# A transformer block's last stages: banks from all eight, and one table for the order of the end

## What was changed

The tables `AT_LAST`, `AT_DELAYED` and `CLS_END` go, and with them the steps of the last pass. In their place `END` lists all its stages in one order; its first three entries stand at step 1 and all others at step 4 of that pass. Stages of that pass, but for `HU0 HU1 U1 NR`, take their bank from all eight; a first use of one of the five others waits for the attention's last use of it. The class rows' stages, which stood at steps 52 to 63, are spread between the token stages, and the layer norm of `CW` is two stages of its own: `CS` (statistics) and `CN` (normalisation). The arithmetic stays the same.

```diff
@@ -52,6 +52,8 @@
 K_PART = [0, 1, 0, 1, 2, 0]
 RH, RD = 8, 32
 RQ = 4
+SHARED, BANKS = 3, 8
+EARLY_END = ("HU0", "HU1", "U1", "NR")
 RANK, FF = 64, 1024
 FT = FF // P
 EPS = 1e-5
@@ -77,7 +79,7 @@
     "H5": 53, "H6": 53, "Q4": 53, "Q5": 53, "H7": 53, "Q6": 54, "Q7": 54, "V0": 56, "V1": 60, "SQ0": 10, "SK0": 12,
     "SQ1": 17, "SK1": 19, "LA": 11, "SS": 25, "GZ": 38, "LB": 43, "XS": 4,
 }
-BESIDE = ("XS", "SQ0", "SK0", "SQ1", "SK1", "LA", "SS", "GZ", "LB")
+BESIDE = ("CS", "CN", "XS", "SQ0", "SK0", "SQ1", "SK1", "LA", "SS", "GZ", "LB")
 FRONT_STAGES = ("FQ0", "FK0", "FQ1", "FK1", "FV0", "FV1", "XS", "SQ0", "SK0", "SQ1", "SK1")
 
 
@@ -85,24 +87,21 @@
     "FQ0": -13, "FK0": -11, "FQ1": -6, "FK1": -5, "FV0": 19, "FV1": 24, "SQ0": -8, "SK0": -7, "SQ1": -3, "SK1": -3,
     "XS": -19,
 }
-AT_LAST = {
-    "VT": 4, "OP0": 4, "OP1": 8, "HT": 12, "RQ0": 12, "RQ1": 12, "RK0": 12, "RK1": 12, "RV0": 15, "RV1": 16,
-    "KT0": 16, "KT1": 16, "KV0": 23, "KV1": 24, "A00": 28, "A01": 28, "Y00": 28, "A02": 28, "Y01": 28, "A03": 28,
-    "Y02": 29, "A10": 34, "Y03": 34, "A11": 34, "Y10": 34, "A12": 34, "Y11": 34, "A13": 34, "Y12": 34, "Y13": 34,
-    "GM": 35, "GV": 37, "WO0": 40, "WO1": 40, "HU": 47, "U1": 52, "H0": 53, "H1": 54, "H2": 54, "Q0": 54, "Q1": 54,
-    "H3": 54, "H4": 54, "Q2": 54, "Q3": 54, "H5": 54, "H6": 54, "Q4": 54, "Q5": 54, "H7": 54, "Q6": 56, "Q7": 56,
-    "V0": 57, "V1": 58, "LA": 10, "SS": 26, "GZ": 38, "LB": 45,
-}
-
-AT_DELAYED = {
-    "HU": 1, "U1": 1, "H0": 4, "H1": 4, "H2": 8, "Q0": 8, "Q1": 8, "H3": 8, "H4": 8, "Q2": 9, "Q3": 9, "H5": 9,
-    "H6": 34, "Q4": 34, "Q5": 34, "H7": 34, "Q6": 37, "Q7": 37, "V0": 39, "V1": 40,
-}
+END_FIRST = 4
+END = [
+    (B - 2, "HU0 HU1 U1"), (B * NG - 1, "NR"), (B - 2, "H0 H1"), (B - 1, "VT0 VT1"), (B - 2, "Q0"),
+    (B - 1, "OP0 OP1"), (B - 2, "H2 H3"), (B - 1, "LA"), (B - 2, "H4 Q1 Q2 Q3"), (B - 1, "HT0 HT1"), (B - 2, "H5"),
+    (B - 1, "RQ0 RK0 RV0 RQ1 RK1 RV1 KT0 KT1 KV0 KV1 SS A00 A01 Y00"),
+    (B - 1, "A02 Y01 Y02 A03 A10 Y03 Y10 A11 A12 Y11 A13 Y12 Y13 GM GV"), (B - 2, "H6 Q4 Q5 Q6"),
+    (B - 1, "GZ WO0 WO1 LB"), (B - 2, "H7 Q7"), (0, "CW CS"), (B - 1, "HU0 HU1"), (B - 2, "V0"), (0, "CN"),
+    (B - 1, "U1"), (B - 2, "V1"), (0, "CT"), (B - 1, "H0 H1 H2"), (0, "CU"), (B - 1, "H3 H4"), (0, "CH"),
+    (B - 1, "H5 H6 H7 Q0 Q1 Q2 Q3 Q4 Q5 Q6 Q7"), (0, "CQ"), (B - 1, "V0 V1"), (0, "CV"),
+]
+DELAYED = ("HU", "U1", "H0", "H1", "H2", "H3", "H4", "H5", "H6", "H7", "Q0", "Q1", "Q2", "Q3", "Q4", "Q5", "Q6", "Q7", "V0", "V1")
 
 PAIRS = ("VT", "HT", "HU")
 
 CLS_START = {"C0": 29, "C1": 34, "C2": 39, "C3": 41, "C4": 43}
-CLS_END = {"CW": 52, "CT": 53, "CU": 54, "CH": 55, "CQ": 56, "CV": 63}
 NR_LAG = 4
 MT_EARLY = 6
 
@@ -117,6 +116,9 @@
 
 def stages(it):
 
+    if it == B:
+        order = [(name, b) for b, names in END for name in names.split()]
+        return [(1 if i < 3 else END_FIRST, name, b) for i, (name, b) in enumerate(order)]
     out = []
     for t in range(STEPS):
         step = STEPS * it + t
@@ -129,17 +131,10 @@
             if front and step == AT_FIRST[name]:
                 out.append((t, name, 1))
             b = it + 1 if front else it - 1
-            if it == B and t == AT_DELAYED.get(name):
-                out += [(t, f"{name}{ft}", B - 2) for ft in range(KC)] if name in PAIRS else [(t, name, B - 2)]
-            if b == B - 2 and name in AT_DELAYED:
+            if not 0 <= b < B or (front and b == 1) or (b == B - 2 and name in DELAYED):
                 continue
-            at = (AT_LAST if b == B - 1 and not front else AT)[name]
-            if not 0 <= b < B or (front and b == 1):
-                continue
-            if at == t:
+            if AT[name] == t:
                 out += [(t, f"{name}{ft}", b) for ft in range(KC)] if name in PAIRS else [(t, name, b)]
-        if it == B:
-            out += [(t, name, 0) for name, at in CLS_END.items() if at == t]
         if (step + MT_EARLY) % GS == 0 and 0 <= (step + MT_EARLY) // GS < B * NG:
             out.append((t, "MT", (step + MT_EARLY) // GS))
     return out
@@ -153,12 +148,13 @@
 def banks():
 
 
-    order = [product_of(name, b) for it in range(-1, B + 1) for _, name, b in stages(it) if name not in BESIDE]
-    final = {key: i for i, key in enumerate(order)}
-    use, held, given_up, uses = {}, set(), [0] * 3, [0] * 3
-    for i, key in enumerate(order):
+    order = [(it, product_of(name, b)) for it in range(-1, B + 1) for _, name, b in stages(it) if name not in BESIDE]
+    final = {key: i for i, (_, key) in enumerate(order)}
+    use, held, given_up, uses = {}, set(), [0] * BANKS, [0] * BANKS
+    for i, (it, key) in enumerate(order):
         if key not in use:
-            bank = min((n for n in range(3) if n not in held), key=lambda n: given_up[n])
+            free = [n for n in range(BANKS if it == B and key[0] not in EARLY_END else SHARED) if n not in held]
+            bank = min(free, key=lambda n: given_up[n])
             use[key] = (bank, uses[bank])
             uses[bank] += 1
             held.add(bank)
@@ -306,12 +302,13 @@
         st_ps = ctx.enter_context(nc.psum_tensor("st_ps", [P, 2, S], F32))
         mx_ps = ctx.enter_context(nc.psum_tensor("mx_ps", [P, 2, S], F32))
         pv_ps = ctx.enter_context(nc.psum_tensor("pv_ps", [P, S], F32))
-        ps = [ctx.enter_context(nc.psum_tensor(f"ps{i}", [P, S], F32)) for i in range(3)]
+        ps = [ctx.enter_context(nc.psum_tensor(f"ps{i}", [P, S], F32))[:, :] for i in range(SHARED)]
+        ps += [mx_ps[:, 0, :], mx_ps[:, 1, :], st_ps[:, 0, :], st_ps[:, 1, :], pv_ps[:, :]]
 
         front_in, small_in, wv_in, rest_in, cls_in = sem("front_in"), sem("small_in"), sem("wv_in"), sem("rest_in"), sem("cls_in")
         x_in, x_high, x_low = sem("x_in"), sem("x_high"), sem("x_low")
-        full = [sem(f"full{i}") for i in range(3)]
-        drained = [sem(f"drained{i}") for i in range(3)]
+        full = [sem(f"full{i}") for i in range(BANKS)]
+        drained = [sem(f"drained{i}") for i in range(BANKS)]
         max_full, max_done = sem("max_full"), sem("max_done")
         st_full, exp_done = sem("st_full"), sem("exp_done")
         pv_done, o_ready = sem("pv_done"), sem("o_ready")
@@ -350,6 +347,8 @@
             i, n = use[key]
             if n:
                 pe.wait_ge(drained[i], n)
+            elif i >= SHARED:
+                pe.wait_ge((max_done, max_done, exp_done, exp_done, o_ready)[i - SHARED], B * NG if i == BANKS - 1 else B * STEPS)
 
         def inc_full(ins, key):
             ins.then_inc(full[use[key][0]], 1)
@@ -1093,9 +1092,11 @@
                     wait_full(dve, key)
                     dve.wait_ge(cls_in, 32)
                     inc_drained(nc.vector.tensor_tensor(crow_end[:, 3, :], bank(key)[0:B, 0:D], clsrow_end, ALU.add), key)
-                    wait_drained(dve, key)
+                elif name == "CS":
+                    wait_drained(dve, ("CW", 0))
                     dve.wait_ge(c_hn, 1)
                     row_stats(crow_end[:, 3, :], B)
+                elif name == "CN":
                     row_norm(crow_end[:, 3, :], crow_end[:, 0, :], B, 2)
                 elif name == "CT":
                     wait_full(dve, key)
@@ -1229,7 +1230,7 @@
                         pool.wait_ge(ln_done, QT * (2 * b + 2))
                         bb = repeat(w("b2").rearrange("p (a n) -> p a n", a=1), 1, QT)
                         nc.gpsimd.tensor_tensor(tails[b].h[:, :, :], tails[b].h[:, :, :], bb, ALU.add).then_inc(hb_done, 1)
-                    elif name == "CW":
+                    elif name == "CS":
                         class_rstd(B, 2)
 
 
```

## The computation

```python
# x: 4 x 1 x 512 x 256; 16 heads of 16; cls_tok: one row of 256
h = tok(x)                        # softmax attention, 16 heads, with w_qkv and w_out
h = concatenate([cls_tok, h])     # one class row ahead of each batch's 512 tokens
h = h + retention(layernorm(h))   # 8 heads: S = g*S + k v^T ; y = q S ; group norm over
                                  # time and head width; * gn_weight + gn_bias; @ Wo.T
h = h + ffn(layernorm(h))         # P = x U1; H = gelu(P V1 + b1); (H U2) V2 + b2
```

## The kernel as it stood

| what | value |
|---|---|
| time, median of 3 runs | 517.01 us (516.46 to 517.02) |
| the profiled execution: time, span | 517.13 us, 515.3 us |
| mean granted TensorE clock | 0.959 |
| busy share of the span: PE, DVE, ACT, POOL | 88%, 64%, 48%, 19% |
| chain that ended last: PE, DVE, issue, ACT | 63%, 25%, 5%, 4% |
| the last attention output is divided by its row sums (VectorE, line 913) at | 424.57 us |

### One profiled run, no edit

One profiled execution on the slowest core, in us unless ns is written; L12 is line 12 of the kernel. 1 busy time (PEld: TensorE's weight loads), 2 busy tenths in 40 slices (PEclk: granted clock), 3 DMA queues, 4 the chain that ended last, 5 costly groups with the idle time before them and its releaser, 6 DMA issues.

```text
span 515.3 us, 7029 instructions
## 1 busy us (share of the span) xinstructions
PE 454.0 (88%) x2494; PEld 229.3 (44%) x2494; DVE 332.4 (64%) x705; ACT 248.3 (48%) x435; POOL 95.8 (19%) x92
## 2 busy tenths in 40 slices
PE   5688999999999888998999888989998868878687
PEld 2333333235665343355664533345543325734445
DVE  2978767878485794577566892787778524365612
ACT  1336757775552546676542456744525654202040
POOL 9427017023300030034200120010000201000200
PEclk9869989999999999999999899999999999999785
DMA  3665004050101200060104000231000000200101
GB/s 117 163 122 220 34 2 122 2 153 14 41 2 50 73 3 0 31 176 1 43 3 111 12 1 0 73 94 42 1 2 1 2 0 0 42 1 1 41 1 41
DMA packets 19658, 23.67 MB, mean 46 GB/s; under 512 B 3100, under 2 KB 17576, under 8 KB 19368
## 3 DMA queue, kind: packets, MB, share of 16 engines
q1 hardware_dynamic: 19624, 23.23, 16.3%
HBM read 6.31 MB, written 2.10 MB: 16 GB/s over the span
## 4 chain that ended last, share of the span: by engine, by line
PE 63%; DVE 25%; issue 5%; ACT 4%; DMA 1%; POOL 1%; SPq 0%; POOLq 0%; DVEq 0%; ACTq 0%
PE ps L455 35%; PE mx_ps L455 10%; DVE negmax L1130 9%; PE pv_ps L455 8%; PE st_ps L455 7%; DVE bst L869 2%; PE ps L491 2%; DMA hn<-xt 1%; DVE h L1052 1%; PE ps L526 1%; ACT probs L833 1%; DVE h L921 1%; DVE split L892 1%; DVE qkf L995 1%; DVE qkf L893 1%
## 5 line engine op out<-in xcount | busy, mean ns | idle before, releaser
L833 ACT ACTIVATE probs<-st_ps 128x512 f32<-128x512 f32 x256 | 145.8, 598 | 118.9 <-PE st_ps L455 117.2
L1130 DVE TENSOR_REDUCE negmax<-mx_ps 128x1 f32<-128x512 f32 x256 | 165.4, 681 | 51.9 <-PE mx_ps L455 50.8
L455 PE MATMUL mx_ps<-kr,qr 96*128 96x512 bf16 x256 | 101.4, 399 | 20.8 <-DVE negmax L1130 14.2
L455 PE MATMUL st_ps<-qr,kr 98*128 98x512 bf16 x256 | 97.0, 383 | 2.8 <-ACT probs L833 1.9
L455 PEld LDWEIGHTS mx_ps<-kr,qr 96*128 96x128 bf16 x256 | 24.7, 98 | 100.9 <-DVE negmax L1130 70.0
L455 PE MATMUL pv_ps<-probs,vaug 128*32 128x512 f32 x512 | 69.1, 612 | 0.0
L455 PEld LDWEIGHTS st_ps<-qr,kr 98*128 98x128 bf16 x256 | 24.8, 98 | 22.1 <-ACT probs L833 11.6
L995 DVE TENSOR_TENSOR qkf<-ps,rpack 128x512 f32<-128x512 f32 x32 | 21.7, 687 | 19.9 <-PE ps L455 19.3
L1219 POOL TENSOR_TENSOR grs<-gvar,mhalf 128x2 f32<-128x2 f32 x4 | 2.8, 690 | 146.5 <-DVE gvar L1032 146.5
L1190 POOL TENSOR_TENSOR vaug<-vstage,fpack 128x512 f32<-128x512 f32 x8 | 10.7, 1332 | 83.2 <-PE pv_ps L455 83.2
L455 PE MATMUL ps<-qblk,hid 128*128 128x512 f32 x48 | 25.6, 625 | 0.0
(11 more groups left out here) (212 smaller groups left out, 722.8 us busy)
## 6 DMA issues: line engine op xcount, KB each, us to landing
qr<-split SPq DMA_DIRECT2D x48, 128.0 KB, 2.4
kr<-split SPq DMA_DIRECT2D x48, 128.0 KB, 2.5
hn<-xt SPq DMA_DIRECT2D x4, 512.0 KB, 4.4
hid<-weights SPq DMA_DIRECT2D x1, 1920.0 KB, 10.7
qblk<-hid SPq DMA_DIRECT2D x12, 128.0 KB, 2.4
out_dram<-hn SPq DMA_DIRECT2D x6, 256.0 KB
rpack<-rest SPq DMA_DIRECT2D x1, 1223.0 KB, 5.5
hid<-front_weights SPq DMA_DIRECT2D x1, 512.0 KB, 4.1
```

Of the source, the lines that this page charges most:

```text
L455: return nc.tensor.matmul(o, a, b, start=start, stop=stop, skip_group_check=check)
L833: nc.scalar.activation(probs[:, kt % 2, j, :], st_ps[:, step % 2, :], ACT.Exp).then_inc(exp_done, 1)
L1130: nc.vector.tensor_reduce(negmax[:, n % 2, m % GS:m % GS + 1], mx_ps[:, m % 2, :], AX, ALU.max, negate=True).then_inc(max_done, 1)
```

## Forecast, written ahead of the run

In the last 90 us TensorE, at full clock, waits in its in-order queue for one of three banks or a class-row product. Terms sum to 13.5 us, 1 us is given back: 504.5 us, 499 to 510 for 8 in 10.

## Measured

Change in run time: -2.5%.

The changed kernel takes 504.75 us (median of 4 runs, 504.63 to 505.34) where the kernel before took 517.01 us: a ratio of 0.9752 with a 95% interval of 0.9705 to 0.9798. The profiled execution has a span of 502.8 us (before 515.3), with the same 7,029 instructions, and a mean granted clock of 0.963.

What follows compares the result with a forecast made beforehand.

Steps and rivals of the forecast that it cites:

- The transposes of the retention's input: Retention's normalised input: with a bank of their own, and projections not waiting for the transposes' banks, 3 us come off.
- The causal products: One starts every 1.91 us, released by VectorE emptying a bank; TensorE's work is nearer 1.6, so six cycles give 1.8 us.
- The order around the group norm: Behind the causal products: the new order around the group norm was to give back 0.7 us.
- The clock ahead of the FFN: Before the last FFN: a denser TensorE queue may keep the granted clock higher, worth 1 us.
- The last FFN: From its first product at 489.04 to the end: 26 us become 19 with all banks free, a gain of 7.
- its 19 us: Last FFN to the end: some 7 us first products hiding GELUs, about 4 second, 2 last, 3 class, 3 adding and storing.
- The 1 us given back for bad places: In-order queues: 1 us deducted for badly standing pieces, such as two GELUs now ahead of ScalarE's first copies.
- The way to slower: Class norm waits behind GpSimd's bias add, its transposes block the last FFN, clock stays low: 519 us; slower had chance 0.03.

## Looking back

### Why the prediction was right

The forecast was 504.5 us and the kernel took 504.75, but two errors of about 3 us cancelled in it: that it came so close is luck.

**The main cause.** Most of the time came from the order of the last batch's FFN, and in it from where the class rows' stages stand. From the first product of that FFN to the end the kernel took 26.26 us before and 16.11 us after, 10.2 of the 15.4 us gained behind the attention. The new order with the three old banks alone keeps 8.3 of these 10.2 us; eight banks in the old order alone give 2.0. With eight banks and the new order, but the class rows back in their old places, this part took 23.02 us, 6.9 more: TensorE waited 2.2 us ahead of the class transposes, the class rows' products stood in one block in front of the second products (those behind the GELU), and these took 6.27 us at a fallen clock instead of 3.65. The other thing that the order changed there, second products in pairs between the first ones (those ahead of the GELU), is worth less: without the pairs, but with the class rows late, eight banks took 23.02 us, with the pairs 24.23. So of the 8.1 us that the order gives with eight banks, the class rows' places carry 6.9 and the pairs 1.2, taken out in this sequence: what the pairs would cost with the class rows spread was not run. Of the 6.9 us, 2.6 are the fallen clock in the second products.

**The transposes of the retention's input, 3 us: right.** The stretch up to the first projection shrank from 14.91 to 12.01 us, 2.9 us. Free banks alone gave 1.2 of it and the order alone 1.1, so the reading "a bank of their own" named only half of it; the two single gains add up to 2.3, and the remaining 0.6 came only with both.

**The causal products, 1.8 us: right.** 13.41 to 11.57 us, and eight banks in the old order gave exactly that; the order alone made them 0.8 us slower. Another 0.65 us came from the stretch between the projections and the first output product, and with the banks too; the sum had no term for it.

**The order around the group norm, a gain of 0.7 us: wrong in sign.** The sum named no wait for this term. The stretch from the last causal output to the next projection grew from 7.13 to 8.39 us. The earlier batch's second products had filled the wait for the group norm; moved behind it, they left TensorE 2.0 us idle, the clock fell, and three of them then took 3.68 us in front of the projection. The fall of the clock set the loss, not the order alone: with the same order and three banks TensorE idled the same 2.0 us, had a granted clock of 0.83 over the stretch instead of 0.69, and the projection started 7.15 us after the copy. With the work put back into the wait, it started 7.05 us after the copy, but the clock fell one wait later and took the 1.3 us back in the projection. What the placement can really bring here is open.

**The clock ahead of the FFN, 1 us: right.** The stretch from the product in front of it to the FFN's first product took 3.24 us instead of 4.50, at a granted clock of 1.00 instead of 0.50. Filling TensorE's idle time in the old kernel gave the same 3.23 us. The step from idling to low clock was right. Within the last FFN the sum had no term for the clock, and the prediction opens with TensorE at full clock, though the granted clock over that part was 0.69 before and 1.00 after. The filled kernel, at full clock until 500 us, was done with its last second product 15.3 us after the FFN's first product, against 18.0 before and 9.8 in the changed kernel. So the clock alone gave 2.7 us there, where the change gave 8.2. That its whole last FFN still took 25.26 us is in part the filling itself, which stood among the last products.

**The last FFN, a gain of 7 us: the wait for the class rows right, the lever in part wrong, the size too small.** The prediction named two waits, for free banks and for the class rows, and built its 19 us on "all banks free". Eight banks alone gave 2.0 us; the class rows' places gave most of it. The sum then counted 3 us of class products on top of everything. In the trace 2.3 us of them stand between the first products while ScalarE works on the GELUs, and the first products with them take 6.3 us, less than the 7 us that the sum had without them. The part measured 16.1 us.

**The 1 us given back for bad places, and the time of the attention.** The two GELUs ahead of ScalarE's first copies cost nothing: in both profiles the copies start 1.5 us after the last attention output is divided by its row sums. Behind the attention the true sum is 15.4 us, not 12.5. But the forecast took the attention as unchanged, and in the profile after it ends at 427.46 us instead of 424.57. TensorE's products up to there stand in the same order in both kernels; what differs is where the granted clock fell, as the last section shows. Four of the five other kernels profiled, all with that same attention, end it between 423.0 and 425.4 us and the fifth at 425.9. So this loss was not a cost of the new order or of the banks.

**The way to slower** (class transposes ahead of the last FFN) is what happened with the class rows put back: it cost 6.9 us of the 15.4 gained behind the attention, where the prediction put it at all of the gain. In the changed kernel it stayed away, because the class norm's two pieces stand ahead of the FFN's first stages: the transposes are done at 486.5 us and the first product starts at 486.7.

### What to carry to other kernels

In an in-order queue, look at which small chain stands in front of the long run before its input is there: here the class rows' places were worth 6.9 us of the last FFN's 10.2. Cut such a chain into pieces and put them where the queue waits or another engine sets the pace. More buffers help where a buffer is what the queue waits for (1.8 us in the causal products), and little where its next instruction itself waits (2.0 us of the FFN's 10.2). Pairs of products that stand interleaved with their activations look costly, with one pair every 2.5 us, but taking them apart alone gave 1.2 us: try each part by itself. Judge a change at the end of a kernel by its own stretch of the trace: the time of the attention, which had not been touched, differed by up to 4.4 us between the profiles.

### What the runs showed of the hardware

The same instruction stream gets a different clock. Busy time by stretches in the attention, of the kernel before and then of the changed one (the clock is the third number from the end):

```profile
180.00:200.00 20.00, 17.29 (x99) 8.77 (x99) 18.52 (x41) 10.31 (x19) 5.07 (x6) 1.00 0.01 2
290.00:310.00 20.00, 16.32 (x87) 8.62 (x88) 18.21 (x41) 9.64 (x18) 5.04 (x6) 0.91 0.01 1
340.00:360.00 20.00, 17.74 (x105) 10.74 (x109) 16.29 (x37) 7.96 (x15) 1.39 (x2) 1.00 0.16 36
396.00:408.00 12.00, 8.51 (x56) 4.25 (x59) 8.95 (x26) 7.04 (x13) 3.82 (x5) 1.00 0.01 1
```

```profile
180.00:200.00 20.00, 17.72 (x97) 8.86 (x96) 18.26 (x41) 9.65 (x18) 5.05 (x6) 0.91 0.01 2
290.00:310.00 20.00, 15.79 (x86) 7.58 (x85) 17.96 (x41) 9.28 (x17) 5.07 (x6) 0.91 0.01 1
340.00:360.00 20.00, 17.67 (x98) 10.72 (x95) 15.96 (x37) 7.33 (x14) 1.39 (x2) 0.91 0.11 27
396.00:408.00 12.00, 9.50 (x55) 5.50 (x53) 10.50 (x31) 5.32 (x10) 2.51 (x5) 0.86 0.00 0
```

In these four places of the changed kernel the clock falls to 1.2 GHz, in one of them in the kernel before. At the last place both wait the same 1.91 us for `z_high`; here are the waiting product and a later one of the same stage, before and after:

```profile
397.97 0.47 PE L455 MATMUL ps<-weights_high,z_high 128*128 128x256 f32 x2 [1.91 <-ACT z_high L782]
...
399.03 0.40 PE L455 MATMUL ps<-weights_high,z_high 128*128 128x256 f32 x2
```

```profile
399.81 0.47 PE L454 MATMUL ps<-weights_high,z_high 128*128 128x256 f32 x2 [1.91 <-ACT z_high L781]
...
401.13 0.63 PE L454 MATMUL ps<-weights_high,z_high 128*128 128x256 f32 x2
```

The clock falls behind the wait in one and not in the other. Over the seven profiles the end of the attention goes with the number of such falls behind 100 us: 424.57 us with one, 425.39 with two, 425.88 with three and 427.46 with four, in kernels that also had a low clock earlier (0.93 over 65 to 90 us); the three kernels with 1.00 there and two falls later ended it between 423.0 and 423.3. The clock also differs between runs of one kernel: with the new order and three banks, runs of 505.67, 508.20 and 509.95 us had mean clocks of 0.976, 0.970 and 0.963. The Trainium skill (TensorE: Matmul & The Clock Gate, Part 1: The HAM clock gate) says that the number of slow products at the start of one and the same kernel is run-variable. The three runs agree as far as their mean clocks go, and the profiles show such differences in the middle of the kernel too. Why the four runs of the changed kernel all had 0.963, and stood within 0.7 us, is open.
